# Order and placement of work in a four-layer attention and feed-forward stack: quantised token codes, similarities of the third attention, down products of the third feed-forward

### Which function is being tuned?

```python
# second feed-forward: tokens and h in 8 bits, one scale for each token; weights in three values
def _act_quant(x):
    scale = 127.0 / jnp.clip(jnp.max(jnp.abs(x), axis=-1, keepdims=True), 1e-05)
    return jnp.clip(jnp.round(x * scale), -128.0, 127.0) / scale
gate = silu(_bitlinear(z, w_gate)); up = _bitlinear(z, w_up)          # z = layernorm(x)
x = x + tanh(g_ffn[1]) * _bitlinear(gate * up, w_down)

# third attention: hc = layernorm(x) (128 tokens), hq = ctx (77 tokens)
Sim = (hc @ w1)[:, :, None] + (hq @ w2)[:, None, :] + einsum('bid,bjd->bij', hc * w3, hq) + b_sim
A = softmax(Sim, axis=2);  hq_hat = einsum('bij,bjd->bid', A, hq)
Batt = softmax(max(Sim, axis=2), axis=1);  hc_bar = einsum('bi,bid->bd', Batt, hc)
x = x + tanh(g_xattn[2]) * (concatenate([hc, hq_hat, hc * hq_hat, hc * hc_bar]) @ W_qv + b_qv)

# third feed-forward: 352 inner columns; tokens, weights and h in FP4 by blocks of 16
h = silu(fp4_linear(z, w_gate)) * fp4_linear(z, w_up)
x = x + tanh(g_ffn[2]) * fp4_linear(h, w_down)

# fourth attention: 16 heads of 8
x = x + tanh(g_xattn[3]) * _L3_xattn_ref(layernorm(x), ctx, ...)
```

### Which lines change?

The token product of the second half (`ZQ <- Z, qi1`) of the second feed-forward is made by POOL, with `inner1(2)` on DVE before its rounding, and POOL's `block_keys` of the fourth attention come behind it. `R2T` is made by ACT during the second attention and multiplied by `centre` on PE. The third attention transposes X itself (`XT4`) and takes rstd in by one DVE operation for each batch that reads the matmul's result and adds the spread bias `CRB`; Z is made by ACT and transposed later; the table loads stand elsewhere. In the third feed-forward `down2(3)` stands before the transposes of batches 4 and 5, and these stand inside the fourth attention's start. Several `keep_busy` rows are taken out or have other lengths.

```diff
         R2T = sb("R2T", [P, B, S])
         CR = sb("CR", [1, B, S])
+        XT4 = H[:, 0:B * P].rearrange("p (b t) -> p b t", b=B)
+        CRB = TMP[:, :, :].rearrange("p b d -> p (b d)")[:, 0:B * S].rearrange("p (b s) -> p b s", b=B)
+        nmr = sb("nmr", [P, B])
         WQV = sb("WQV", [P, 4, P])
         bqv = sb("bqv", [P, P])
         XB = A2[:, 0:B * P].rearrange("p (b d) -> p b d", b=B)
         HQT, ZHT, WAD = (A2[:, k * B * P:(k + 1) * B * P].rearrange("p (b d) -> p b d", b=B) for k in range(3))
-        mxc = sb("mxc", [P, B])
...
-            rsqrt_and_guard(3, 1, 1e-5 / 127.0, s_f1_tiny)
+            rsqrt_and_guard(3, 1, 1e-5 / 127.0, s_tiny)
+            eng.wait_ge(s_z_inverse, 1)
+            v.tensor_tensor(ZQ[:, HB:B, :], Z[:, HB:B, :], qi1[:, HB:B].unsqueeze(2).to_broadcast([P, HB, P]),
+                            ALU.mult).then_inc(s_tiny, 1)
             eng.wait_ge(s_wf1_code, 1)
             v.memset(H2P[0][:, :, I0:384], 0.0).then_inc(s_pads, 1)
-            block_keys(H3, KT3, KB3, hmask3, s_kb3, 4)
+            eng.wait_ge(s_z_q, 2)
+            block_keys(H3, KT3, KB3, hmask3, s_kb, 4)
             rsqrt(4, 0)
             rsqrt(4, 1)
             eng.wait_ge(s_ld_qv, 32)
+            eng.wait_ge(s_s_norm, 4)
             add_bias(bqv, 2, s_z_ready, z_count(4, 1))
...
+                    if l == 2 and k == 1:
+                        eng.wait_ge(s_ld_a2, 64)
+                        act(R2T[:, :, :], CT[:, :, :], ACT.Identity, scale=w3col[:, 2:3],
+                            bias=w3col[:, 0:1]).then_inc(s_r2t, 1)
...
-            less_mean(3, 1, range(HB, HB + 1))
             silu1(0)
-            less_mean(3, 1, range(HB + 1, HB + 3))
+            less_mean(3, 1, range(HB, HB + 2))
             silu1(1)
-            less_mean(3, 1, range(HB + 3, B))
+            less_mean(3, 1, range(HB + 2, B))
+            def centred_r2t(g):
+                eng.wait_ge(s_sim_psum, g + 1)
+                evac(half(R2T, g), OB[g][:, 0:HB * S].rearrange("p (b s) -> p b s", s=S), s_r2t)
+
             silu1(2)
+            centred_r2t(0)
+            centred_r2t(1)
             silu1(3)
             scale1(0)
+
+            def spread_bias(g):
+                eng.wait_ge(s_sim_psum, 2 + g + 1)
+                evac(half(CRB, g), OB[g][:, 0:HB * S].rearrange("p (b s) -> p b s", s=S), s_cr)
+
+            spread_bias(0)
             z_codes_transposed(1)
+            spread_bias(1)
             silu1(4)
...
-            nc.scalar.preload_act_table(ACT.Exp)
-            for g in range(2):
-                z_transposed(4, g)
-            for g in range(2):
+            def tokens_of_similarity(g):
+                eng.wait_ge(s_zt_psum, ZTN[4] - 2 + g + 1)
+                evac(half(XT4, g), cols(TB[g]), s_zt)
+
+            def normalised4(g):
+                eng.wait_ge(s_rstd, 8 + g + 1)
+                eng.wait_ge(s_sim_tokens, 2 * g + 1)
+                for b in range(g * HB, (g + 1) * HB):
+                    act(Z[:, b, :], X[:, b, :], ACT.Identity, scale=rstd[:, b:b + 1],
+                        bias=nmr[:, b:b + 1]).then_inc(s_z_ready, 1)
+
+            def exponentials4(g):
                 eng.wait_ge(s_s_sub, 2 + g + 1)
                 act(half(PR, g), half(PR, g), ACT.Exp).then_inc(s_s_exp, 1)
+
+            def z4_transposed(g):
+                eng.wait_ge(s_zt_psum, ZTN[4] + g + 1)
+                evac(half(ZT, g), cols(OB[g]), s_zt)
+
+            tokens_of_similarity(0)
+            tokens_of_similarity(1)
+            nc.scalar.preload_act_table(ACT.Exp)
+            normalised4(0)
+            exponentials4(0)
+            normalised4(1)
+            exponentials4(1)
+            z4_transposed(0)
             eng.wait_ge(s_bt_sub, 1)
             act(be[:, 1, :], be[:, 0, :], ACT.Exp, accum_out=bm[:, 1:2]).then_inc(s_bt_exp, 1)
-            nc.scalar.preload_act_table(ACT.Silu)
+            z4_transposed(1)
             for g in range(2):
                 eng.wait_ge(s_pt_psum, 2 + g + 1)
                 evac(half(PT, g)[0:S], SBK[2 + g][0:S, :].rearrange("p (b d) -> p b d", d=P), s_pt)
-            eng.wait_ge(s_kb3, B)
+            eng.wait_ge(s_kb, 2 * B)
             for g in range(2):
                 eng.wait_ge(s_hq_psum, g + 1)
                 evac(half(HQT, g), cols(OB[g]), s_hqt)
+            nc.scalar.preload_act_table(ACT.Silu)
...
-            h2_transposed(range(4, 6))
 
 
             attention(6, H3, float(H3.e) ** -0.5, None, H1.units,
-                      behind=lambda: h2_transposed(range(6, 8)))
+                      behind=lambda: h2_transposed(range(5, 8)), beside=lambda: h2_transposed(range(4, 5)))
 
...
-            limits1(0)
...
+            limits1(0)
...
             scale_b = z_scale(1, top_b)
             code_scale1(0, guarded)
-            inverse_b = z_inverse(1, scale_b)
-            z_codes(1, z_times(1, inverse_b))
+            eng.wait_ge(s_dve_step, scale_b)
+            v.reciprocal(qi1[:, HB:B], qd1[:, HB:B]).then_inc(s_z_inverse, 1)
             inner1(2)
+            eng.wait_ge(s_tiny, 3)
+            ts(half(ZC, 1), half(ZQ, 1), ROUND, ROUND, ALU.add, ALU.subtract).then_inc(s_z_q, 1)
             top1(2)
...
-            eng.wait_ge(s_ld_a2, 64)
-            eng.wait_ge(s_ct, 2)
-            ts(R2T[:, :, :], CT[:, :, :], w3col[:, 2:3], w3col[:, 0:1], ALU.mult, ALU.add).then_inc(s_r2t, 1)
             eng.wait_ge(s_f1_o, HB)
             out_factors1(0)
             for b in range(HB):
                 update1(b)
-            stats_of(4, 0, XR[3] + HB)
             out_factors1(1)
             eng.wait_ge(s_f1_o, HB + 2)
             for b in (HB, HB + 1):
                 update1(b)
-            eng.wait_ge(s_x_ready, XR[3] + HB + 2)
-            for b in (HB, HB + 1):
-                step(v.bn_stats(stats[:, b, :], X[:, b, :]))
-            normalise(4, 0)
+            stats_of(4, 0, XR[3] + HB)
             eng.wait_ge(s_f1_o, B)
             for b in (HB + 2, HB + 3):
                 update1(b)
-            eng.wait_ge(s_x_ready, XR[4])
-            for b in (HB + 2, HB + 3):
-                step(v.bn_stats(stats[:, b, :], X[:, b, :]))
-            mean_and_variance(1)
-
+            stats_of(4, 1, XR[4])
+
+            def scaled_mean(g):
+                eng.wait_ge(s_rstd, 8 + g + 1)
+                stt(nmr[:, hb(g)], meanvar[:, hb(g), 0], -1.0, rstd[:, hb(g)],
+                    ALU.mult, ALU.mult).then_inc(s_sim_tokens, 1)
+
+            def similarity(g):
+                eng.wait_ge(s_scores, 2 + g + 1)
+                eng.wait_ge(s_cr, 4)
+                for i in range(HB):
+                    b = g * HB + i
+                    step(stt(PR[:, b, :], SBK[g][:, i * S:(i + 1) * S], rstd[:, b:b + 1], CRB[:, b, :],
+                             ALU.mult, ALU.add))
+                settle()
+                maxima = v.tensor_reduce(mx[:, hb(g)], half(PR, g), AX.X, ALU.max)
+                maxima.then_inc(s_sim_tokens, 1)
+                eng.wait_ge(s_sim_tokens, 2 * g + 2)
+                tt(half(PR, g), half(PR, g), mx[:, hb(g)].unsqueeze(2).to_broadcast([P, HB, S]),
+                   ALU.subtract).then_inc(s_s_sub, 1)
 
             eng.wait_ge(s_ld_qv, 32)
-            softmax_in(0, 3)
-            normalise(4, 1)
-            softmax_in(1, 4)
-
-            v.tensor_copy(mxc[:, :], mx[:, :]).then_inc(s_mx_ready, 1)
+            scaled_mean(0)
+            similarity(0)
+            scaled_mean(1)
+            similarity(1)
             sum_a = softmax_sum(0, 3)
...
-                keep_busy(3, SBK[2])
+                    keep_busy(3, SBK[2])
+                else:
+                    beside(0)
                 queries(0)
                 if l == 2:
                     eng.wait_ge(s_v, 4)
                 else:
-                    keep_busy(3, SBK[2])
-                eng.wait_ge(kname, B)
+                    beside(1)
+                eng.wait_ge(kname, B * (1 + l // 6))
                 if l == 2:
...
                 if b == 0:
                     eng.wait_ge(s_a_on, H1.units)
+                    eng.wait_ge(s_cr, 3)
                 if b == HB:
+                    eng.wait_ge(s_cr, 4)
                     eng.wait_ge(s_x_ready, XR[3])
                 if b == HB + 2:
                     eng.wait_ge(s_x_ready, XR[3] + HB)
...
 
             gate_up1(range(0, 2))
             eng.wait_ge(s_x_ready, XR[3])
-            keep_busy(3, OB[1])
+            eng.wait_ge(s_r2t, 1)
+            for g in range(2):
+                mm(OB[g][:, 0:HB * S], centre[:, :], half(R2T, g).rearrange("p b s -> p (b s)"),
+                   start=True, stop=True).then_inc(s_sim_psum, 1)
             gate_up1(range(2, 3))
-            keep_busy(3, OB[1])
             gate_up1(range(3, 4))
-            keep_busy(6, OB[1])
+            eng.wait_ge(s_cr, 2)
+            for g in range(2):
+                eng.wait_ge(s_r2t, 2 + g)
```

(111 more changed lines are left out.)

### What does the profiler show before the change?

How to read it: one execution, slowest core, us unless ns; L and a number is a source line. 1 busy time by engine, 2 the same in 40 slices (tenths; PEclk the granted TensorE clock), 3 DMA queues, 4 the chain that set the end, 5 groups by cost and what they waited for, 6 DMA issues and landing times.

```text
span 237.1 us, 4072 instructions
## 1 busy us (share of the span) xinstructions
PE 204.0 (86%) x1434; PEld 146.1 (62%) x1434; DVE 185.5 (78%) x505; ACT 139.3 (59%) x267; POOL 76.4 (32%) x106
## 2 busy tenths in 40 slices
PE   6978897899899857787899788769999999999895
PEld 3664454665788524444499476645767888774375
DVE  4489899978974889996648879967896888478882
ACT  6567898768867473961523644443666755644640
POOL 5143250186698694024204510334020002021300
PEclk9999999999999997999999999999999999999999
DMA  5565303322221000000000000000000000000002
GB/s 152 136 179 146 106 1 28 31 11 16 15 14 13 0 0 0 3 0 0 1 4 0 0 3 0 0 0 0 3 0 3 1 0 3 0 3 0 0 0 88
DMA packets 25874, 5.69 MB, mean 24 GB/s; under 512 B 17806, under 2 KB 25599, under 8 KB 25855
## 3 DMA queue, kind: packets, MB, share of 16 engines
q1 hardware_dynamic: 25855, 5.45, 11.8%
HBM read 4.23 MB, written 0.52 MB: 20 GB/s over the span
## 4 chain that ended last, share of the span: by engine, by line
PE 49%; DVE 31%; ACT 10%; issue 5%; POOL 3%; DVEq 0%; POOLq 0%; ACTq 0%
PE OB L2177 10%; PE TB L2151 5%; PE SB L1884 4%; PE SB L2138 4%; ACT H L1124 2%; PE OB L1884 2%; DVE HQ L1677 2%; DVE H L1308 2%; DVE hm L1158 2%; DVE HQ L1686 2%; DVE f4a L1158 2%; DVE HC L1684 2%; PE OB L2414 1%; PE OB L2197 1%; PE OB L2498 1%
## 5 line engine op out<-in xcount | busy, mean ns | idle before, releaser
L1884 PE MATMUL SB<-identb 128*128 128x512 bf16 x110 | 28.8, 379 | 1.1 <-ACT H L1124 1.1
L745 ACT ACTIVATE HQ<-TB 128x512 f32<-128x512 f32 (+1 forms) x36 | 18.9, 527 | 17.9 <-PE TB L2151 17.4
L2177 PEld LDWEIGHTS OB<-VC,HQ 128*128 128x128 f32 x240 | 27.9, 192 | 2.0 <-ACT HQ L745 1.2
L2177 PE MATMUL OB<-VC,HQ 128*128 128x81 f32 (+2 forms) x240 | 28.6, 273 | 0.2
L1378 DVE TENSOR_REDUCE mxu<-SB 128x8 f32<-128x616 f32 x24 | 18.0, 792 | 7.8 <-PE SB L2138 7.8
L602 POOL TENSOR_SCALAR veps<-meanvar 128x4 f32<-128x4 f32 x9 | 2.8, 316 | 63.5 <-DVE meanvar L1163 63.5
L2151 PE MATMUL TB<-ident,SP 128*128 128x128 f32 x120 | 17.4, 276 | 1.4
L963 ACT ACTIVATE SP<-SP,rstd 128x616 f32<-128x616 f32 x24 | 18.0, 801 | 0.4 <-DVE SP L1384 0.4
L1384 DVE TENSOR_TENSOR SP<-SB,mxu 128x616 f32<-128x616 f32 x24 | 18.0, 791 | 0.0
L1884 PE MATMUL OB<-identb 128*128 128x512 bf16 x44 | 14.4, 422 | 2.2 <-POOL identb L594 2.2
L2151 PEld LDWEIGHTS TB<-ident,SP 128*128 128x128 f32 x120 | 13.3, 142 | 4.4 <-issue 4.4
(11 more groups left out here) (417 smaller groups left out, 528.8 us busy)
## 6 DMA issues: line engine op xcount, KB each, us to landing
X<-in_x SPq DMA_DIRECT2D x2, 256.0 KB, 3.7
C<-in_ctx SPq DMA_DIRECT2D x2, 154.0 KB
WF<-in_L_ffn_w_gate SPq DMA_DIRECT2D x2, 128.0 KB, 2.5
WF<-in_L_ffn_w_up SPq DMA_DIRECT2D x2, 128.0 KB, 2.4
WF<-in_L_ffn_w_gate SPq DMA_DIRECT2D x1, 256.0 KB, 2.8
WF<-in_L_ffn_w_up SPq DMA_DIRECT2D x1, 256.0 KB, 3.2
WF<-in_L_ffn_w_down SPq DMA_DIRECT2D x1, 256.0 KB, 4.1
WIN<-in_L_ffn_W_in SPq DMA_DIRECT2D x1, 256.0 KB
```

The costliest lines, as they stand in the source:

```text
L745: act(dst, src, ACT.Copy).then_inc(name, 1)
L1884: mm(bank_[:, :], identb[:, :], identb[:, :].unsqueeze(1).to_broadcast([P, 4, P]), start=True, stop=True)
L2177: last = mm(copies_of(hd, i, at, k), PTT[:, u % 2, i * hd.ch + c, :], vc[:, u * hd.ub + i, c, 0:k].unsqueeze(1).to_broadcast([P, hd.copies ...
```

### How long did it take before?

| | before |
|---|---|
| device time, median of 3 runs | 238.8 us (238.66 to 239.11) |
| the profiled execution's own time | 238.89 us |
| its span | 237.1 us, 4072 instructions |
| PE busy | 204.0 us (86%) |
| PE weight loads busy | 146.1 us (62%) |
| DVE busy | 185.5 us (78%) |
| ACT busy | 139.3 us (59%) |
| POOL busy | 76.4 us (32%) |
| chain that ended last, by engine | PE 49%, DVE 31%, ACT 10%, issue 5%, POOL 3% |

### Faster or slower?

Change in run time: -3.3%.

| | before | after |
|---|---|---|
| device time, median | 238.96 us (238.66 to 239.19, 4 runs) | 231.21 us (230.03 to 231.80, 4 runs) |
| the profiled execution's own time | 238.89 us | 230.70 us |
| its span | 237.1 us | 228.8 us |
| PE / DVE / ACT / POOL busy | 204.0 / 185.5 / 139.3 / 76.4 us | 200.1 / 182.3 / 144.6 / 76.8 us |
| chain that ended last | PE 49%, DVE 31%, ACT 10%, POOL 3% | PE 53%, DVE 25%, ACT 14%, POOL 2% |

The ratio of the times is 0.967, 95% interval 0.9625 to 0.9716: 7.75 us faster, where 7.6 us were forecast (231.2 us). VectorE's share of the chain fell and ScalarE's rose, as R2T and the eight normalisations of the third attention went from VectorE to ScalarE.

The account below looks back on a forecast made before the run. The prediction took serial hand-overs between engines, not one busy engine, as the bound in all three places: 1.5 + 3.7 + 2.7 = 7.9 us, 238.8 - 7.9 = 230.9 us, stated as 231.2 us; range 229.0 to 234.2 us.

Parts of the forecast that it names:

- The third term: Start of the fourth attention: X's first-half update, waiting 2.78 us until 161.03, can run at about 158.3 after reordering: 2.7 us.
- the first two: Second feed-forward, 1.5 us off VectorE; third attention, products on C about 3.7 us earlier beside that.
- the last step from 230.9 to 231.2 us: Whole kernel: allowance because ScalarE or GpSimd's product may catch some of the summed gain.
- What ScalarE gives back: Third attention: Exp load, eight normalisations and two more evictions in a row return about 1.5 us of about 5 us.
- The token product: Second feed-forward: the second half's token-code product, 0.94 us, goes to GpSimd while VectorE runs the next gate product.
- The earlier first SiLU: Second feed-forward: with shorter waits on VectorE, it was to pay for ScalarE's four more evictions; no separate size.
- the forecast's way to the other side: Third attention: fewer fillers drop the clock to 1.2 GHz, doubling TensorE's 9.7 us run; about 240.5 us; slower 0.03.

### Why the kernel got faster by what was forecast, and where the sum was wrong

The forecast was 231.2 us, the kernel takes 231.21 us: 7.75 us less than the 238.96 us of before. The mechanism held in all three places: VectorE relieved in the second feed-forward, a shorter chain in the third attention, an earlier update of X at the end of the third feed-forward. That the total was met to 0.01 us is luck. The third term was 0.9 us too large, the first two 0.3 us and 0.7 us too small, and the last step from 230.9 to 231.2 us was a guessed allowance.

**The main cause is the third attention.** Put back alone, with R2T (the context times the weights of the similarity) and the filler matmuls that go with it (their results nobody reads), the kernel takes 235.95 us: 4.7 of the 7.75 us come back. The three parts put back singly cost 4.7, 2.4 and 1.3 us, 8.4 us in all, 0.65 us more than the whole, so the shares are rough to that extent. X is now transposed raw and multiplied by centred weights while VectorE still takes the statistics; rstd (one over each token's standard deviation) comes in afterwards, in the operation that adds the bias. From the first update of X in the second feed-forward to the products of the probabilities with the context C it takes 12.83 us instead of 16.71 us, 3.9 us less, where 3.7 us had been forecast. From these products to the last update of X another 0.5 us went, which the forecast didn't have; one cause that the traces show is that the second transposition of the probabilities now stands ahead of these products and not between them. With everything else kept and only the transposes of X held back until rstd was known, the kernel took 235.09 us, 3.9 us more (3.3 us of it in the attention's stretch of the trace, part of which may be a stretch of half clock). In that trace the attention is still 1.1 us shorter than before (25.26 against 26.38 us). So the early transposes carry most of this gain; VectorE's lighter load and the Silu load behind the stage would not do it alone.

**What ScalarE gives back was foreseen, but too high.** The forecast had VectorE's last subtraction ahead of the exponentials about 5 us earlier and 1.5 us of that given back by ScalarE (which makes 3.5 us, not the 3.7 us of its sum). Counted from the first update, the subtraction ends at 8.66 us instead of 13.22 us, 4.6 us earlier, and the products on C start 4.17 us behind its end instead of 3.49 us: 0.7 us given back. First the line of before, then that of after:

```profile
114.61 0.48 DVE L1217 TENSOR_TENSOR SG<-SB,mx 128x308 f32<-128x308 f32 x1
...
107.91 0.48 DVE L1638 TENSOR_TENSOR SG<-SG,mx 128x308 f32<-128x308 f32 x1
```

Still, ScalarE's row (table load, eight normalisations, two exponentials) bounded the stage. With the load of its table for Exp moved into its idle 1.70 us between two evictions, the attention took 1.16 us less and the kernel 229.54 us; then the chain runs through VectorE's softmax.

The Trainium skill, "ScalarE: Activation LUTs", section "What ACT_TABLE_LOAD costs", gives about 1283 ns for the load itself, and the trace agrees with its 1.28 us. The same section of the Trainium skill adds about 1380 ns of drain for every switch to a different set of tables. Here the load starts 0.01 us behind the end of the eviction ahead of it and the next instruction 0.02 us behind its own end, so no such drain shows, and moving the load saved less than the load's own length.

**The second feed-forward: 1.84 us for 1.5 us, with terms missing on either side.** The token product, moved to GpSimd, was put at 0.94 us; with this move alone undone (GpSimd's block keys back in their place with it) the kernel took 1.3 us more, 232.53 us, and the stretch of its trace 0.87 us more. The forecast counted neither that the rounding behind the product takes 0.43 us instead of 0.81 us, nor that VectorE waits 0.58 us for GpSimd's product. R2T's 0.60 us left the place between the last code scale and the first update. The earlier first SiLU was expected only to pay for ScalarE's new evictions; in the trace the first gate product runs 6.13 us behind the stage's first maximum instead of 7.14 us. Part of this 1.0 us is paid later, as three small operations now stand behind the second gate product: at the stage's second maximum 0.8 us are left (8.95 against 9.78 us; read from the traces, it was not undone alone). These add up to about 2.3 us, 0.5 us more than was measured.

What the traces have against it is the clock. A slice of 2.00 us with a granted clock of 0.73 holds 1.08 us at half clock (1.2 GHz); counted so, the changed kernel has 6.8 us at half clock in this stretch and the kernel before 3.4 us. Three of the kernels tried here (the down products put back, the table load moved, eight fillers added) have the changed kernel's program up to the end of this stretch and also 6.8 us at half clock; they took 23.92, 23.80 and 23.61 us. The kernel with the transposes of X held back has the same program up to there too, but had 3.4 us at half clock and took 22.63 us: 0.85 us less than the changed kernel, and 2.7 us less than before. First after, then before, then the kernel with the transposes held back; each line has the stretch, its length, busy time and instructions of TensorE's matmuls, its weight loads, VectorE, ScalarE and GpSimd, then TensorE's granted clock, DMA share and GB/s:

```profile
86.00:88.00 2.00, 1.42 (x7) 0.72 (x5) 1.42 (x6) 1.65 (x3) 1.18 (x2) 0.73 0.00 0
88.00:90.00 2.00, 1.31 (x7) 0.70 (x7) 1.97 (x5) 0.92 (x2) 1.98 (x4) 0.50 0.00 0
90.00:92.00 2.00, 2.00 (x8) 1.25 (x7) 1.50 (x6) 0.69 (x1) 2.00 (x5) 0.50 0.00 0
92.00:94.00 2.00, 2.00 (x13) 1.15 (x11) 1.97 (x6) 1.87 (x3) 1.33 (x3) 0.57 0.00 0
...
90.00:92.00 2.00, 1.31 (x7) 0.69 (x5) 1.97 (x4) 0.62 (x2) 1.57 (x3) 0.69 0.00 0
92.00:94.00 2.00, 2.00 (x8) 1.07 (x7) 1.97 (x5) 0.67 (x1) 0.00 (x0) 0.50 0.00 0
94.00:96.00 2.00, 1.43 (x14) 0.72 (x12) 1.97 (x8) 1.52 (x3) 0.00 (x0) 0.95 0.00 0
...
90.00:92.00 2.00, 1.70 (x7) 1.17 (x8) 1.91 (x4) 1.13 (x3) 2.00 (x4) 0.50 0.00 0
92.00:94.00 2.00, 2.00 (x10) 0.91 (x9) 1.74 (x4) 0.98 (x3) 2.00 (x4) 0.64 0.00 0
```

Whether moving R2T and taking out fillers paid within this stretch is doubtful. With R2T back on VectorE, ScalarE's four evictions gone and the old fillers back (the kernel with the third attention undone), it took 23.05 us, all at full clock: 0.4 us less than the changed kernel.

The Trainium skill, "SBUF — State Buffer", section "Who interferes with whom", says that a VectorE instruction with two inputs in SBUF contends with a GpSimd instruction that reads SBUF, and that a `tensor_scalar` in a 2-port mode contends with GpSimd. The traces agree: the same rounding takes 0.81 us beside GpSimd's block keys and 0.43 us with these put behind it, and the product took 0.94 us beside them and 0.69 us in the first half, without them.

**The step that failed in size is the third term: "it can run at about 158.3: 2.7 us".** The update of X's first half was to run as soon as VectorE was free, since the down product no longer stands behind the transposes of GpSimd's product. It does run earlier, but by 1.82 us, and still waits 0.98 us for TensorE. With the order put back alone the kernel took 233.59 us, 2.4 us more. The other 1.0 us is the clock: in the changed kernel's trace TensorE has 1.2 GHz from about 148.3 to 151.8 us, the 12 down matmuls take 2.06 us instead of 1.68 us and six more 1.49 us instead of 0.83 us. In two kernels whose trace shows full clock there (the one with the load moved and the one with the transposes held back), with this stretch's program unchanged, it took 29.92 and 29.91 us, 2.86 us less than before: then VectorE doesn't wait, and the forecast size is met. Eight fillers ahead of it held the clock and brought 0.6 us of the stretch, but only 0.3 us in the time, which is within the spread. Why the clock falls in one trace and not in another, behind nearly the same work of TensorE (0.94 and 0.97 of 2.00 us busy in the slice before), stays open.

The clock was also the forecast's way to the other side, put in the third attention. There it stayed at 1.00 in the changed kernel; it fell in the second feed-forward and at the end of the third. Executions of the changed kernel have a mean granted clock of 0.993 (230.03 us) or 0.978 (230.70, 231.73, 231.80 us). Over 228 us that is about 3 us and 10 us at half clock (an estimate from these means; the trace, at 0.978, shows 6.8 and 3.4 us in the two places), so about 7 us more at half clock went with 0.7 to 1.8 us more time. Of the 19 executions of the kernel before beside the experiments, three have 0.978 or 0.979 and took 240.2 to 240.3 us, the others 238.4 to 239.9 us. But among these, six with 1.000 took 239.2 to 239.5 us and nine with 0.993 took 238.4 to 238.9 us, so the mean clock alone does not order the times.

### What carries over to other kernels?

A factor for each row, such as rstd, and a mean that centred weights remove, can come in after the matmul, so that transposes and matmuls run while the statistics are still being taken: worth 3 to 4 us here (3.3 us in the trace, 3.9 us in the times, when only the early transposes were given up). When work moves to an engine that had been idle, lay out that engine's new row with its table loads, and put each load into a wait of that engine. Between short chained stages, count the matmuls at both clock levels, since less filler may cost more clock than it saves matmuls (the second feed-forward took 23.05 us with the old fillers at full clock, and 23.48 us without them); and compare stretches between equal marks, since spans alone hid 1 us of clock and 1 us of start.

### What did the runs show of the hardware that was not expected?

- The granted clock fell in some traces and not in others at the same place of the same program: the third feed-forward took 30.96 us with the fall and 29.92 us without it, the second 23.48 us with 6.8 us at half clock and 22.63 us with 3.4 us.
- The start of a run up to the second feed-forward varied from 76.25 to 77.47 us, in traces of kernels with the same program up to there.
- A ScalarE table load of 1.28 us followed the instruction ahead of it, and let the next one follow, within 0.02 us.
- Beside GpSimd's block keys a VectorE rounding of 128x512 took 0.81 us instead of 0.43 us.
